# Four blocks of two whole steps per unit in an attention kernel with spiking gates, instead of five blocks of one and a half or two

## The chip, the cores and the metric

The kernel runs on one core of a Trainium2 chip. The metric is the time of one execution on the device, in microseconds (us); lower is better.

## What is computed

For each of 16 batches of 1024 tokens with 256 features, the reference computes (cut to what matters):

```python
xn = layernorm(x)
# attention: 16 heads of 16 features, keys and values are the queries
q = einsum('bnhd,hed->bnhe', xn.reshape(B, N, 16, 16), Wq)
attn = softmax(einsum('bnhe,bmhe->bhnm', q, q) * 4)
s = einsum('bhnm,bmhe->bnhe', attn, q).reshape(B, N, 256) @ Wp.T + bp
# feed-forward, five steps of a spiking neuron on its output
h = square(relu(xn @ W_fc.T))
y = h @ W_proj.T
g = silu(count_of_spikes(y) / 5)
out = x + s * g
```

## The kernel before

The scores of a batch are cut into units: four heads and 512 queries, eight units a batch. A unit has eight steps, one for each 128 keys; a step has two tiles of two heads each, so a unit has 16 tiles and a batch 128. For each tile TensorE (PE) makes the scores (`score_tile`, two products of 49 rows on the upper and the lower half of the array's rows), ScalarE takes the exponential into one of eight tiles of `e`, and PE later makes the weighted sums (`sums`): for a whole step four products of 32 columns that run beside each other, each in two passes of fp32. There are two score buffers in PSUM, so tile n waits for the exponential of tile n - 2.

The order of PE's work is written out by hand. `BLOCKS` cuts a unit's 16 tiles into blocks, and `TURNS` strings the blocks of a batch together. In each turn PE makes the sums of as many tiles as the block has, those that lie `LAG` tiles back, then the first two score tiles, then side work, then the third score tile; in a block of four, three fifths of the side work stand ahead of the third tile, two fifths behind it, and the fourth tile ends the turn. `sums` joins two neighbouring tiles into a whole step of 512 columns and makes what is left over as a half step of 256. With `LAG` 7 and blocks of 3, 4, 3, 3, 3, a block of three is one and a half steps.

The side work is everything else on PE: for the present batch the feed-forward layers FC and Y and the output projection PROJ, cut into pieces that work on one half of the rows each, so that two pieces run beside each other (12 pieces a group for FC, 96 for Y, 24 for PROJ); for the next batch whole groups on all rows: the transposes XT, the queries Q and the row constants C. `plan` deals them out to the turns: `stretches` cuts a batch's turns into four stages, `streams` names the groups of each stage and its lengths, `slot_starts` spreads the lengths over the turns, and `PLAIN` names the whole groups of stage 2, each with the stretch of 12 columns in which it stands and whether it takes that stretch's first or last turn. `BANK` says which of three PSUM banks a group uses; `bank_free` lets a group wait until the one before it in that bank has been emptied by VectorE (`x_split`, `q_split`, `c_rows`, `relu`, `y_out`, `add_bias`). An emptying of XT or Q is two VectorE operations, a high part and what is left.

VectorE, GpSimd and ScalarE work through lists of tasks of their own. Each task has a position in turns, partly from `plan`, partly written as numbers, some of them in the 40 turns of a middle batch and brought into a batch's own stages by `placed`; the list is sorted by it. Each engine runs its list strictly in that order, with semaphores between the engines. Batches 1 to 14 are a loop of two batches a pass; batch 0 and batch 15 are written out, and batch 15 has no next batch to prepare.

Of the kernel before, what the change touches and what calls it, by code (L numbers as in the profile page):

```python
# [38 lines left out]
ROUND = 2  # L39


LAG = 7
BLOCKS = {0: 3, 3: 4, 7: 3, 10: 3, 13: 3}
SHARE = [3, 4, 3, 3, 3]
TURNS = [(2 * TT * unit + at, length) for unit in range(UNITS) for at, length in BLOCKS.items()]
LAP = 2
AHEAD = 4
# [49 lines left out]
FC, Y, PROJ, XT, Q, C = "fc", "y", "proj", "xt", "q", "c"  # L97
# [29 lines left out]

def stretches(first, last):

    return (0, 4, 16, 29, 40) if first else (0, 9, 18, 27, 36) if last else (0, 9, 18, 31, 40)  # L130


def streams(first, last):


    early = [[(0, FC, k) for k in range(1, 8)] + [(-1, PROJ, 2), (-1, PROJ, 3)],
             [(0, FC, k) for k in range(8)] + [(-1, PROJ, 2)]]
    second = [[(0, Y, 0), (0, FC, 8), (0, Y, 1)], [(-1, PROJ, 3), (0, Y, 1), (0, Y, 0)]]
    if first:
        early = [[(0, FC, k) for k in range(AHEAD, KF)], [None] + [(0, FC, k) for k in range(AHEAD, KF - 1)]]  # L140
        second = [[(0, Y, 0), (0, FC, 8), (0, Y, 1)], [(0, FC, 7), (0, Y, 1), (0, Y, 0)]]
    return [(early, [12] * len(early[0])), (second, [60, 48]),
            ([[(0, FC, k) for k in range(9, 16)] + [(0, PROJ, 0), (0, PROJ, 1)], [(0, FC, k) for k in range(8, 16)] + [(0, PROJ, 0)]], [12] * 9),
            ([[(0, Y, 2), None if last else (1, FC, 0), (0, Y, 3)], [(0, PROJ, 1), (0, Y, 3), (0, Y, 2)]], [60, 48])]


def slot_starts(begin, end, lengths):


    share = [SHARE[i % len(BLOCKS)] for i in range(begin, end)]  # L150
    at, slot, starts = 0, begin, []
    for n, length in enumerate(lengths):
        upto = max(slot + 1, begin + round((at + length) / sum(lengths) * (end - begin)))
        own = share[slot - begin:upto - begin]
        starts += [(at + length * sum(own[:i]) / sum(own), slot + i) for i in range(upto - slot)]
        at, slot = at + length, upto
    return starts


def plan(first, last, exact):  # L160


    slots, ends = [[] for _ in TURNS], {}
    begins = stretches(first, last)
    for n, (pair, lengths) in enumerate(streams(first, last)):
        if not pair[0]:
            continue
        starts = slot_starts(begins[n], begins[n + 1], lengths)
        pieces = []
        for rows, groups in enumerate(pair):  # L170
            at = 0
            for group in groups:
                if group is None:
                    at += 12
                    continue
                kind = group[1]
                for i in range(PIECES[kind]):
                    pieces.append((at, rows, group, i))
                    at += COLUMNS[kind]
        opened = {pair[1][0]}  # L180
        for at, rows, group, i in sorted(pieces):
            kind = group[1]
            slot = [index for start, index in starts if start <= at + 1e-6][-1]
            own = [other for other in pieces if other[2] == group]
            later = group in opened or any(other[0] < at - COLUMNS[kind] * i for other in own if other[1] != rows)
            if exact:
                if i == PIECES[kind] - 1 and later:
                    slots[slot].append(group + (None, 0, True, True))
            else:
                slots[slot].append(group + (rows, i, not later, later))  # L190
            if i == PIECES[kind] - 1 and later:
                ends[group] = slot + 0.99
        if last:
            continue
        whole = []
        if n == 1:
            whole = [(XT, k, (6 if first else 10) + k) for k in range(2)]
        if n == 2:
            at = [[index for start, index in starts if 12 * half - 1e-6 <= start < 12 * half + 12 - 1e-6] for half in range(9)]
            whole = [(kind, k, at[half][which]) for kind, k, half, which in PLAIN]  # L200
        for kind, k, slot in whole:
            if not (exact and kind == C):
                slots[slot].append((1, kind, k, None, 0, True, True))
                ends[(1, kind, k)] = slot + 0.98
    if exact:
        for pieces in slots:
            pieces.sort(key=lambda piece: piece[2] if piece[1] == Y else 0)
    ahead = [(0, FC, k) for k in range(AHEAD)] if first else []
    for group in ahead:
        ends[group] = -1.0 + 0.1 * group[2]  # L210
    return ahead, slots, ends


def placed(first, last, at):

    usual, own = stretches(False, False), stretches(first, last)
    n = max(n for n in range(4) if usual[n] <= at)
    return own[n] + (at - usual[n]) * (own[n + 1] - own[n]) / (usual[n + 1] - usual[n])


class Signals:
# [51 lines left out]
def build(nc, x, wq_t, wq_e, wp_s, bp, wfc_t, wfc_rows, wproj_t, consts, q_scratch, c_scratch, q_own_scratch,  # L273
# [6 lines left out]
    with ctx:  # L280
# [277 lines left out]
        def _(pe):  # L558
            def run(s, exact):
# [174 lines left out]
                def body(b, parity, first, last):  # L734
# [47 lines left out]
                    for (at, length), pieces in zip(TURNS, slots):  # L782
                        if at >= LAG:
                            sums(b, at - LAG, at - LAG + length)
                        elif not first:
                            sums(b - 1, 2 * STEPS + at - LAG, 2 * STEPS + at - LAG + length)
                        score_tile(b, at)
# [11 lines left out]
                for (kind, k), free in zip(TAIL, ((s.y_set, B * 4), (s.s_set, (B - 1) * 4 + 2))):  # L799
                    if not exact:  # L800
                        pe.wait_ge(*free)
                        pe.wait_ge(s.res_set, (B - 1) * 8 + 6)
                        tail_pair(k, 0)
                sums(B - 1, 2 * STEPS - LAG, 2 * STEPS)
                for (kind, k), free in zip(TAIL, ((s.y_set, B * 4), (s.s_set, (B - 1) * 4 + 2))):
# [76 lines left out]
        def _(dve):  # L882
# [9 lines left out]
            def run(s, exact):  # L892
# [238 lines left out]
                def body(b, parity, first, last):  # L1131
# [3 lines left out]
                    tasks = []  # L1135

                    def usual(at):
                        return placed(first, last, at)
# [27 lines left out]
                        for k in range(2, 4):  # L1166
                            tasks.append((36.6 + (k - 2), spikes, (b, k, range(SPIKE_STEPS))))
                    if not last:
                        (stats_at, stats_by), (apply_at, apply_by) = ((0.6, 0.3), (3.0, 0.3)) if first else ((4.0, 0.5), (8.6, 0.4))
                        for t in range(TT):  # L1170
                            tasks.append((stats_at + stats_by * t, ln_stats, (b + 1, t)))
                            tasks.append((apply_at + apply_by * t, ln_apply, (b + 1, t)))
                    elif not exact:
                        tasks.append((usual(17.0), reduce_bounds, ()))
                        tasks.append((usual(24.0), set_flag, ()))
# [3 lines left out]
                    for unit in range(-1, UNITS - 1):  # L1179
                        of, which = (b, unit) if unit >= 0 else (b - 1, UNITS - 1)  # L1180
                        at = len(BLOCKS) * (unit + 1) + 1.4
                        if unit >= 0 or not first:
                            tasks.append((at, take_sums, (of, which)))
                            tasks.append((at + 0.01, normalise, (of, which)))
                            if which % 2:
                                wait_for = {-1: 1.1, 1: 0.8, 3: 3.9 if not last else 1.0, 5: 2.3}[unit]
                                tasks.append((at + wait_for, split_sums, (of, which // 2)))
                                tasks.append((at + wait_for + 0.01, turn_sums, (of, which // 2)))
                    for _, task, args in sorted(tasks, key=lambda task: task[0]):
# [17 lines left out]
        def _(pool):  # L1207
# [5 lines left out]
            def run(s, exact):  # L1213
# [51 lines left out]
                def body(b, parity, first, last):  # L1265
                    _, _, ends = plan(first, last, exact)
                    tasks = []
                    for (offset, kind, k), at in ends.items():
                        if kind == FC:
                            tasks.append((at, square_h, (b, k)))  # L1270
                        if kind == Q and not exact:
                            tasks.append((at, square_q, (b + 1, k)))
                    if not last:
                        tasks.append((2.8 if first else 8.6, inv_std, (b + 1,)))
                        tasks += [(len(BLOCKS) * (NG + g + 1) + 1.4, place_v, (b + 1, g)) for g in range(NG)]
                    elif not exact:
                        tasks.append((placed(first, last, 11.0), square_weights, ()))
                    for _, task, args in sorted(tasks, key=lambda task: task[0]):
                        task(*args)
# [41 lines left out]
```

## Time and profile before

| | |
|---|---|
| median of three runs | 2478.75 us (2477.44 to 2481.17) |
| span of the profiled execution | 2478.1 us |
| PE busy | 2409.4 us, 97% |
| ScalarE busy | 1998.7 us, 81% |
| VectorE busy | 1525.2 us, 62% |
| GpSimd busy | 728.3 us, 29% |

The span is the profiled execution's own time from its first to its last instruction; the median of the runs lies 0.65 us above it. A busy PE is not PE at its peak, because the ends of matmuls are modelled; what a turn costs is read from the starts of neighbouring rows.

### The profile page before, as it was taken

The page shows a single profiled execution, that of the slowest core. Times are in us where ns is not written, and L with a number is a line of the kernel's source. Part 1 is how long each engine was busy: PE and PEld are TensorE (multiplying, and loading weights), DVE is VectorE, ACT ScalarE, POOL GpSimd, SP SyncE. Part 2 cuts the span into 40 slices and gives each one's busy share as a digit, 9 for nine tenths or more (in the row PEclk, how much of TensorE's full clock was granted, in tenths as well). Part 3 has the DMA queues.
Part 4 walks back from the last instruction along what each step waited for, and adds up shares of the span by engine and source line. Part 5 has one row for each costly group of instructions (what it writes and reads, how often), then busy time and mean ns, then how long its engine had stood idle before and what let it go on. Part 6 is the DMA issues. An engine that isn't in the chain of part 4 may idle for free.

```text
span 2478.1 us, 67896 instructions
## 1 busy us (share of the span) xinstructions
PE 2409.4 (97%) x25556; PEld 1007.1 (41%) x25556; DVE 1525.2 (62%) x2579; ACT 1998.7 (81%) x2123; POOL 728.3 (29%) x681
## 2 busy tenths in 40 slices
PE   6999999999999999999999999999999999999996
PEld 2434344443444434344343444434444343443343
DVE  7356665566555676565666655665566765656664
ACT  3878888888888888888888888888888888888785
POOL 5123322233322233222333222333222332223420
PEclk8999999999999999999999999999999999999999
DMA  5021120201203011030211202112020110302100
GB/s 144 11 61 45 37 86 19 75 32 53 69 19 88 33 46 61 27 96 19 58 48 39 84 19 74 32 56 68 18 88 35 46 61 26 97 19 59 65 19 27
DMA packets 61645, 127.60 MB, mean 51 GB/s; under 512 B 15889, under 2 KB 17170, under 8 KB 58898
## 3 DMA queue, kind: packets, MB, share of 16 engines
q1 hardware_dynamic: 61042, 122.86, 15.9%
q8 instruction: 215, 3.52, 0.6%
q14 instruction: 100, 0.82, 0.1%
q10 hardware_dynamic: 288, 0.39, 0.1%
HBM read 89.11 MB, written 34.08 MB: 50 GB/s over the span
## 4 chain that ended last, share of the span: by engine, by line
PE 94%; DVE 2%; ACT 2%; issue 1%; DMA 0%; ACTq 0%; SPq 0%; POOL 0%; DVEq 0%; POOLq 0%
PE acc L668 39%; PE scores L695 22%; PE aux L581 14%; PE aux L572 13%; PE aux L587 2%; PE aux L563 2%; ACT e L868 2%; PE aux L637 2%; PE aux L649 1%; DMA q_scratch<-q_lo 0%; DVE cnt L996 0%; DMA const<-consts 0%; DVE h_t L984 0%; DVE acc_t L1030 0%; DVE r L978 0%
## 5 line engine op out<-in xcount | busy, mean ns | idle before, releaser
L868 ACT ACTIVATE e<-scores 128x1024 f32<-128x1024 f32 x2048 | 1956.7, 1025 | 427.5 <-PE scores L695 424.7
L668 PE MATMUL acc<-e,v_ones 128*32 128x512 f32 (+1 forms) x10240 | 1015.5, 514 | 7.3 <-issue 4.1
L695 PE MATMUL scores<-query_stack,key_stack 49*128 49x512 f16 x4096 | 693.0, 382 | 20.4 <-ACT e L868 16.1
L1244 POOL TENSOR_TENSOR r_squared<-r 128x512 f32<-128x512 f32 x256 | 268.6, 1049 | 902.3 <-DVE r L978 883.8
L668 PEld LDWEIGHTS acc<-e,v_ones 128*32 128x32 f32 x10240 | 267.5, 109 | 476.8 <-issue 356.7
L572 PE MATMUL aux<-xn_t,w_fc 64*128 64x512 f16 x3024 | 452.2, 377 | 2.7 <-DVE y_sb L959 1.8
L581 PE MATMUL aux<-w_proj,h_t 64*128 64x256 f16 x6144 | 436.0, 269 | 0.0
L695 PEld LDWEIGHTS scores<-query_stack,key_stack 49*128 49x128 f16 x4096 | 157.9, 94 | 593.6 <-ACT e L868 513.4
L581 PEld LDWEIGHTS aux<-w_proj,h_t 64*128 64x128 f16 x6144 | 333.3, 94 | 98.9
L1247 POOL TENSOR_TENSOR h_t<-r_squared,h_t 128x512 f16<-128x512 f32 x256 | 308.9, 1207 | 37.3 <-POOL r_squared L1244 1.7
L1009 DVE STREAM_TRANSPOSE acc_t<-acc 128x512 f32<-128x512 f32 x128 | 91.4, 714 | 309.4 <-PE acc L668 307.2
L572 PEld LDWEIGHTS aux<-xn_t,w_fc 64*128 64x128 f16 x3024 | 170.4, 95 | 166.7 <-issue 2.7
L996 DVE SCALAR_TENSOR_TENSOR cnt<-y_sb,cnt 128x512 f32<-128x512 f32 x256 | 224.3, 876 | 7.7
L978 DVE TENSOR_SCALAR r<-aux 128x512 f32<-128x512 f32 x254 | 173.1, 681 | 62.2 <-PE aux L572 61.3
L1232 POOL COPY v_ones<-x_tok 128x512 f32<-128x512 f32 x64 | 39.6, 621 | 574.7 <-PE acc L668 574.7
L984 DVE SCALAR_TENSOR_TENSOR h_t<-aux,r 128x512 f16<-128x512 f32 x256 | 177.0, 692 | 32.9 <-ACT r L846 6.5
L959 DVE TENSOR_SCALAR y_sb<-aux 128x512 f32<-128x512 f32 x64 | 41.2, 686 | 190.2 <-PE aux L581 190.2
L587 PE MATMUL aux<-w_p,res 64*128 64x256 f16 x1488 | 142.1, 269 | 0.0
L587 PEld LDWEIGHTS aux<-w_p,res 64*128 64x128 f16 x1488 | 106.4, 94 | 23.2
L1226 POOL TENSOR_TENSOR q_sq<-q_hi 128x512 bf16<-128x512 f16 x64 | 66.6, 1041 | 160.7 <-DVE q_hi L919 160.7
L919 DVE TENSOR_SCALAR q_hi<-aux 128x512 f16<-128x512 f32 x64 | 43.6, 682 | 101.9 <-PE aux L563 101.9
L945 DVE TENSOR_SCALAR xn_t<-aux 128x512 f16<-128x512 f32 x60 | 41.5, 691 | 91.8 <-PE aux L637 91.8
(74 smaller groups left out, 1064.6 us busy)
## 6 DMA issues: line engine op xcount, KB each, us to landing
key_stack<-q_scratch SPq DMA_DIRECT2D x381, 64.0 KB
query_stack<-q_scratch SPq DMA_DIRECT2D x381, 64.0 KB
x_tok<-x SPq DMA_DIRECT2D x16, 1024.0 KB, 4.9
x_out<-x SPq DMA_DIRECT2D x32, 512.0 KB, 3.8
out<-x_out SPq DMA_DIRECT2D x31, 512.0 KB, 2.7
q_scratch<-q_hi SPq DMA_DIRECT2D x32, 256.0 KB
q_scratch<-q_lo SPq DMA_DIRECT2D x32, 256.0 KB
query_stack<-c_scratch SPq DMA_DIRECT2D x128, 4.0 KB
```

The costliest lines, as they stand in the source:

```text
L572: return nc.tensor.matmul(bank[:, :], w_fc16[here, x, part, f * P:(f + 1) * P], xn_t16[parity][here, y, part, half * HALF:(half + 1) * HAL ...
L581: return nc.tensor.matmul(bank[:, t * D:(t + 1) * D], h_t16[here, x, f, col:col + P], w_proj16[here, y, f, :], start=begins and i == 0, st ...
L587: return nc.tensor.matmul(bank[:, t * D:(t + 1) * D], res16[here, x, half, pair, col:col + P], w_p16[here, y, pair, :], start=begins and i ...
L668: ins = nc.tensor.matmul(acc[STRIP * n:STRIP * (n + 1), cols], v_ones[:, j, G * g + n, :], e[:, tile, n % 2, cols], start=j == 0 and low = ...
L695: return nc.tensor.matmul(bank, key_stack[base:base + 49, at, j * P:(j + 1) * P], query_stack[base:base + 49, at, half * HALF:(half + 1) * ...
L868: nc.scalar.activation(e[:, tile % NE, :, :], scores[tile % 2][:, :, :], ACT.Exp, scale=4.0 if exact else SCORE_SCALE).then_inc(s.exp_done, 1)
L978: nc.vector.tensor_scalar(r[:, k % 2, :], bank[:, :], 0.0, 1.0 if exact else HS ** 0.5 / (XS * WS), ALU.max, ALU.mult).then_inc(s.relu_set, 1)
L984: nc.vector.scalar_tensor_tensor(h_t16[:, 0, k % KF, :], bank[:, :], HS ** 0.5 / (XS * WS), r[:, k % 2, :], ALU.mult, ALU.mult).then_inc(s ...
L996: nc.vector.scalar_tensor_tensor(cnt[:, k, :], y_sb[:, k % 2, :], thresholds[n], cnt[:, k, :], ALU.is_ge, ALU.add).then_inc(s.cnt_link, 1)
L1009: nc.vector.transpose(acc_t[:, :, :].rearrange("p c r -> p (c r)"), acc[:, :]).then_inc(s.acct_set, 1)
L1244: nc.gpsimd.tensor_tensor(r_squared[:, :], tile, tile, ALU.mult).then_inc(s.rsq_set, 1)
L1247: nc.gpsimd.tensor_tensor(h_t16[:, 1, f, :], r_squared[:, :], h_t16[:, 0, f, :], ALU.subtract).then_inc(s.h_set, 1)
```

## The change

Blocks of four tiles only, so that a unit is four turns of two whole steps and a batch has 32 turns. `LAG` becomes 8. The stages, the positions of the side work and the positions of the other engines' tasks are written for 32 turns; `placed` keeps its old scale of 40 for those given in it.

```diff
-LAG = 7
-BLOCKS = {0: 3, 3: 4, 7: 3, 10: 3, 13: 3}
-SHARE = [3, 4, 3, 3, 3]
+LAG = 8
+BLOCKS = {0: 4, 4: 4, 8: 4, 12: 4}
+SHARE = [1, 1, 1, 1]
+FORTIETHS = (0, 9, 18, 31, 40)
...
 def stretches(first, last):
 
-    return (0, 4, 16, 29, 40) if first else (0, 9, 18, 27, 36) if last else (0, 9, 18, 31, 40)
+    return (0, 3, 13, 24, 32) if first else (0, 7, 14, 21, 28) if last else (0, 7, 15, 25, 32)
...
-    return [(early, [12] * len(early[0])), (second, [60, 48]),
+    return [(early, [12 * len(early[0])]), (second, [60, 48]),
...
-            whole = [(XT, k, (6 if first else 10) + k) for k in range(2)]
+            whole = [(XT, k, (5 if first else 8) + k) for k in range(2)]
...
-    usual, own = stretches(False, False), stretches(first, last)
-    n = max(n for n in range(4) if usual[n] <= at)
+    own = stretches(first, last)
+    n = max(n for n in range(4) if FORTIETHS[n] <= at)
...
-                        (stats_at, stats_by), (apply_at, apply_by) = ((0.6, 0.3), (3.0, 0.3)) if first else ((4.0, 0.5), (8.6, 0.4))
+                        (stats_at, stats_by), (apply_at, apply_by) = ((0.5, 0.25), (2.4, 0.25)) if first else ((3.2, 0.4), (6.9, 0.32))
```

The other numbers that change are of the same kind as the last. These tables set the order and stay as they are:

```python
BANK = {FC: [k % KF % 3 for k in range(16)], Y: [1, 2, 1, 2], PROJ: [2, 0, 2, 0], XT: [0, 0, 2, 0], Q: [0, 2, 2, 1], C: [1, 0]}
PLAIN = [(XT, 2, 0, 0), (XT, 3, 1, 0), (Q, 0, 1, -1), (Q, 1, 3, 0), (Q, 2, 3, -1), (Q, 3, 5, 0), (C, 0, 5, -1), (C, 1, 7, 0)]
```

How it moves PE's instructions shows at two places in stage 2 of a middle batch. First the transposes XT 3 (`const,x_tok`) and the first queries Q 0 (`w_q16`), before; `aux0` to `aux2` are the three banks, and `xn_t` with `w_fc` is FC:

```order
L637 MATMUL aux0<-const,x_tok 128x128 [waits bounded_xn_set,bounded_hhi_set]
L637 MATMUL aux0<-const,x_tok 128x128 x3
L383 REGISTER_ALU
L695 MATMUL scores1<-query_stack,key_stack 128x512 [waits bounded_exp_done]
L695 MATMUL scores1<-query_stack,key_stack 128x512
L668 MATMUL acc<-e,v_ones 32x256 [waits bounded_exp_done]
...
L751 REGISTER_ALU
L563 MATMUL aux0<-xn_t0,w_q16 128x512 [waits bounded_xnt_set]
L563 MATMUL aux0<-xn_t0,w_q16 128x512 x2
```

and now:

```order
L573 MATMUL aux1<-xn_t1,w_fc 128x512
L752 REGISTER_ALU
L638 MATMUL aux0<-const,x_tok 128x128 [waits bounded_xn_set,bounded_hhi_set]
L638 MATMUL aux0<-const,x_tok 128x128 x3
L752 REGISTER_ALU
L564 MATMUL aux0<-xn_t0,w_q16 128x512 [waits bounded_xnt_set]
L564 MATMUL aux0<-xn_t0,w_q16 128x512 x2
L384 REGISTER_ALU
L696 MATMUL scores1<-query_stack,key_stack 128x512 [waits bounded_exp_done]
```

Between the two groups stood a score tile, a run of sums, two more score tiles and side work; now nothing does. Further on in the same stage stand Q 1 and Q 2, both in the bank `aux2`. Before, the first of them ends a turn, and the second has a turn of its own behind it:

```order
L563 MATMUL aux2<-xn_t0,w_q16 128x512 [waits bounded_xnt_set,bounded_hhi_set]
L563 MATMUL aux2<-xn_t0,w_q16 128x512 x2
L383 REGISTER_ALU
L695 MATMUL scores1<-query_stack,key_stack 128x512 [waits bounded_exp_done]
...
L563 MATMUL aux2<-xn_t0,w_q16 128x512 [waits bounded_xnt_set,bounded_qlo_set]
L563 MATMUL aux2<-xn_t0,w_q16 128x512 x2
```

and now, with Q 3 and C 0 (`q_sq,head_sum`) three turns later:

```order
L564 MATMUL aux2<-xn_t0,w_q16 128x512 [waits bounded_xnt_set,bounded_hhi_set]
L564 MATMUL aux2<-xn_t0,w_q16 128x512 x2
L564 MATMUL aux2<-xn_t0,w_q16 128x512 [waits bounded_xnt_set,bounded_qlo_set]
L564 MATMUL aux2<-xn_t0,w_q16 128x512 x2
...
L564 MATMUL aux1<-xn_t0,w_q16 128x512 [waits bounded_xnt_set,bounded_hhi_set]
L564 MATMUL aux1<-xn_t0,w_q16 128x512 x2
L650 MATMUL aux1<-q_sq,head_sum 16x512 [waits bounded_sq_set,bounded_qlo_set]
L650 MATMUL aux1<-q_sq,head_sum 16x512
```

The second group of each pair waits on the semaphore of VectorE's second operation on the first (`qlo_set`, or `xnt_set` for XT), as it did before; the turn between them is gone.

## Rows read from the trace of the kernel before

**Rows 1.** The page: busy engines, and the chain that ended last by engine.
```profile
PE 2409.4 (97%) x25556; PEld 1007.1 (41%) x25556; DVE 1525.2 (62%) x2579; ACT 1998.7 (81%) x2123; POOL 728.3 (29%) x681
...
PE 94%; DVE 2%; ACT 2%; issue 1%; DMA 0%; ACTq 0%; SPq 0%; POOL 0%; DVEq 0%; POOLq 0%
```
**Rows 2.** VectorE's reduction once a batch: in batch 1 (start, us), first and last start.
```profile
306.82 1.21 DVE L932 TENSOR_REDUCE c_min<-c_row 16x1 f32<-16x1024 f16 x1
...
L932 DVE TENSOR_REDUCE c_min<-c_row x16: 1207/1207/1208, 28.9 to 2262.8; 16x1 f32<-16x1024 f16 x16
```
**Rows 3.** Order of time, turns 5 and 6 of batch 5: start, us, engine, line [idle<-releaser].
```profile
814.55 1.50 PE L668 MATMUL acc<-e,v_ones 128*32 128x256 f32 x16
...
815.99 0.61 PE L695 MATMUL scores<-query_stack,key_stack 49*128 49x512 f16 x4
...
816.43 1.46 PE L572 MATMUL aux<-xn_t,w_fc 64*128 64x512 f16 x12
...
817.73 0.38 PE L695 MATMUL scores<-query_stack,key_stack 49*128 49x512 f16 x2
...
818.04 1.92 PE L668 MATMUL acc<-e,v_ones 128*32 128x512 f32 x16
...
819.89 0.60 PE L695 MATMUL scores<-query_stack,key_stack 49*128 49x512 f16 x4
...
821.40 0.10 PEld L695 LDWEIGHTS scores<-query_stack,key_stack 49*128 49x128 f16 x2 [0.53 <-ACT e L868]
...
821.63 0.81 PE L572 MATMUL aux<-xn_t,w_fc 64*128 64x512 f16 x5
...
822.31 0.10 PEld L695 LDWEIGHTS scores<-query_stack,key_stack 49*128 49x128 f16 x2 [0.37 <-ACT e L868]
...
822.64 0.64 PE L668 MATMUL acc<-e,v_ones 128*32 128x512 f32 x4
```
**Rows 4.** Groups of instructions by line and shape: sums on PE.
```profile
L668 PE MATMUL acc<-e,v_ones 128*32 128x512 f32 x6144 | 787.7, 600 | 5.9 <-DVE acc_t L1009 3.1 <-issue 2.7
...
L668 PE MATMUL acc<-e,v_ones 128*32 128x256 f32 x4096 | 321.4, 385 | 1.4 <-issue 1.4
```
**Rows 5.** Order of time, turn 11 of batch 5 and the next turn's start.
```profile
837.20 1.92 PE L668 MATMUL acc<-e,v_ones 128*32 128x512 f32 x16
...
842.45 0.64 PE L668 MATMUL acc<-e,v_ones 128*32 128x512 f32 x4
```
**Rows 6.** Order of time: XT 3 and its emptying, then Q 1, batch 5.
```profile
871.01 0.66 PE L637 MATMUL aux<-const,x_tok 128*128 128x128 f32 x4
871.60 0.39 PE L695 MATMUL scores<-query_stack,key_stack 49*128 49x512 f16 x2
871.70 0.69 DVE L945 TENSOR_SCALAR xn_t<-aux 128x512 f16<-128x512 f32 x1 [0.75 <-PE aux L637]
...
872.43 0.69 DVE L952 SCALAR_TENSOR_TENSOR xn_t<-aux,xn_t 128x512 f16<-128x512 f32 x1
...
882.83 0.82 PE L563 MATMUL aux<-xn_t,w_q 128*128 128x512 f16 x3
883.58 0.39 PE L695 MATMUL scores<-query_stack,key_stack 49*128 49x512 f16 x2
```
**Rows 7.** Order of time: Q 3 on PE and VectorE's first operation on it, batch 5.
```profile
893.69 0.82 PE L563 MATMUL aux<-xn_t,w_q 128*128 128x512 f16 x3
...
896.14 0.65 DVE L919 TENSOR_SCALAR q_hi<-aux 128x512 f16<-128x512 f32 x1
```
**Rows 8.** PE gaps in batch 15; stretches: us, five engines busy, granted clock, DMA, GB/s.
```profile
2303.81 1.73 PE L668 MATMUL acc<-e,v_ones 128*32 128x512 f32 x8 [2.73 <-issue]
...
2377.08 1.47 PE L572 MATMUL aux<-xn_t,w_fc 64*128 64x512 f16 x12 [1.85 <-DVE y_sb L959]
...
2303.80:2307.20 3.40, 3.39 (x18) 0.80 (x20) 0.00 (x0) 1.08 (x2) 0.00 (x0) 0.54 0.44 118
2374.00:2377.40 3.40, 1.55 (x16) 0.32 (x10) 3.23 (x9) 2.47 (x3) 0.00 (x0) 1.00 0.04 14
```

More of the change, by code:

```diff
@@ L141, in streams @@
         second = [[(0, Y, 0), (0, FC, 8), (0, Y, 1)], [(0, FC, 7), (0, Y, 1), (0, Y, 0)]]
-    return [(early, [12] * len(early[0])), (second, [60, 48]),
-            ([[(0, FC, k) for k in range(9, 16)] + [(0, PROJ, 0), (0, PROJ, 1)], [(0, FC, k) for k in range(8, 16)] + [(0, PROJ, 0)]], [12] * 9),
+    return [(early, [12 * len(early[0])]), (second, [60, 48]),
+            ([[(0, FC, k) for k in range(9, 16)] + [(0, PROJ, 0), (0, PROJ, 1)], [(0, FC, k) for k in range(8, 16)] + [(0, PROJ, 0)]], [108] if last else [12] * 9),
             ([[(0, Y, 2), None if last else (1, FC, 0), (0, Y, 3)], [(0, PROJ, 1), (0, Y, 3), (0, Y, 2)]], [60, 48])]
@@ L214, in placed @@
 def placed(first, last, at):
-    usual, own = stretches(False, False), stretches(first, last)
-    n = max(n for n in range(4) if usual[n] <= at)
-    return own[n] + (at - usual[n]) * (own[n + 1] - own[n]) / (usual[n + 1] - usual[n])
+    own = stretches(first, last)
+    n = max(n for n in range(4) if FORTIETHS[n] <= at)
+    return own[n] + (at - FORTIETHS[n]) * (own[n + 1] - own[n]) / (FORTIETHS[n + 1] - FORTIETHS[n])
 class Signals:
@@ L1185, in body @@
                             if which % 2:
-                                wait_for = {-1: 1.1, 1: 0.8, 3: 3.9 if not last else 1.0, 5: 2.3}[unit]
+                                wait_for = {-1: 0.9, 1: 0.65, 3: 3.1 if not last else 0.8, 5: 1.85}[unit]
                                 tasks.append((at + wait_for, split_sums, (of, which // 2)))
@@ L1273, in body @@
                     if not last:
-                        tasks.append((2.8 if first else 8.6, inv_std, (b + 1,)))
+                        tasks.append((2.2 if first else 6.9, inv_std, (b + 1,)))
                         tasks += [(len(BLOCKS) * (NG + g + 1) + 1.4, place_v, (b + 1, g)) for g in range(NG)]
```

## Prediction

> **What bounds the kernel now.** The page first [rows 1]: TensorE is busy for 97% of the span, ScalarE for 81%, VectorE for 62%, and the chain that ended last is 94% PE. The program is a line of PE work, so the question is what sets the pace of that line from turn to turn. A middle batch takes 150.46 us: from batch 1 to batch 14 the same VectorE reduction moves from 306.82 to 2262.84 us, which is 13 batches [rows 2].
>
> The order of time of two neighbouring turns shows the pace [rows 3]. A turn of three starts at 814.55 and the next at 818.04: 3.49 us, and PE waits for nothing in it. Then a turn of four lasts to 822.64: 4.60 us. In it the weight loads of the third and fourth score tile stood idle for 0.53 and 0.37 us until an exponential had ended. A score tile needs the exponential of the tile two before it (two score buffers), so in a turn of four, tile 2 waits for tile 0's and tile 3 for tile 1's. The reader is to see that a turn of four has a floor of 4.60 us, set by ScalarE, with room in it of 0.69 us for side work after the third score tile (from 821.63, where its side work began, to some 822.32). Six of the eight turns of four in each middle batch take this 4.60 us.
>
> **The change, part by part.**
>
> *Sums.* Now 6144 instructions of 512 columns and 4096 of 256 [rows 4], in five runs a unit; then 8192 of 512 columns in four. Two whole steps take 1.85 us (818.04 to 819.89), one and a half 1.44 (814.55 to 815.99): 0.41 to 0.43 us a half step, so the columns cost the same whole or halved. What goes is one run a unit: some 0.15 us left in a run beside its columns, and about 0.1 us of the 0.31 between the last score tile and the run (817.73 to 818.04), together 0.25 us. 128 runs fewer would give 32 us. The Trainium skill, TensorEngine Tiling (Array Packing), Key Properties, says that changing the tiling mode drains TensorE; by that rule alone the sum would be 2478 - 32 = 2446 us. The rows agree that a switch costs, and go against the result: a turn of four ends by an exponential, not by PE.
>
> *Turns.* All 32 turns of a batch are now of four. At the floor they take 32 x 4.60 = 147.2 us. On top comes what doesn't fit into the room behind the third tile:
> - Transposes (XT) in turns 8, 9 and 15. Turn 11 of the kernel before holds what turns 8 and 9 will hold, and takes 837.20 to 842.45 = 5.25 us [rows 5]: 0.65 each, about as much in turn 15: 1.95. An XT group thus costs 0.69.
> - The second C group in turn 23: some 0.4, estimated.
> - Turns with 16 pieces of FC put four on one half of the rows behind the third tile (12 pieces of FC run from 816.43 to 817.73, two at a time, 0.216 us a pair; 4 x 0.216 = 0.86 against 0.69): 0.17 in four turns. With smaller excesses elsewhere, and second halves that follow their first halves within a turn: 1.35 in all, estimated.
>
> *Three collisions.* Stage 2 had 13 turns for nine stretches of side work, and has 10. Its table places XT 3 and Q 0, Q 1 and Q 2, Q 3 and C 0 in the first and last turn of a stretch; with one turn to a stretch each pair now stands in one turn, back to back (turns 16, 18, 21), and each pair has the same PSUM bank. The second of a pair waits until VectorE has emptied the bank. PE takes its work in order, so two score tiles, and with them ScalarE, wait behind it. The price stands in the rows of before [rows 6]: XT 3 begins at 871.01, VectorE reads the bank from 871.70 and ends at 872.43 + 0.69 = 873.12; without a wait PE went on at 871.60. That is 1.52 us, and with the signal and the switch not yet paid some 1.65. A Q group's two VectorE operations are of the same form and length (the first took 0.65 [rows 7]). Below: 1.4, the two operations alone. Above: 3.3, if VectorE comes late, as it did where it finished split sums first and took up Q 3 only at 896.14, though PE had begun that group at 893.69 [rows 7]. I take 1.65, as VectorE has nothing else between the two of each pair in the new order, and the split sums have moved further ahead of Q 3. A Q group costs 0.86 (0.75 from its start at 882.83 to the next tile, 0.1 to enter), 0.65 behind another whole group; C 0.43. Behind the third tile stand four pieces of FC (0.43), then:
>  turn 16: 0.43 + 0.69 + 1.65 + 0.65 - 0.69 = 2.73
>  turn 18: 0.43 + 0.86 + 1.65 + 0.65 - 0.69 = 2.90
>  turn 21: 0.43 + 0.86 + 1.65 + 0.43 - 0.69 = 2.68
>  together 8.3 us.
>
> *Other engines.* Their tasks keep their order almost everywhere; the positions are those of before times 0.8. The waits that grow, if any, are in the three turns above. Loads of the next batch's stacks follow the last C group, which is now in turn 23 of 32 rather than 28 of 40: nine turns, over 40 us, remain. Cost zero; if that cover failed, the first score tile of a batch would be late.
>
> **Sum.** 147.2 + 1.95 + 0.4 + 1.35 + 8.3 = 159.2, plus 0.2 for the loop's branch, which is in the measured batch: 159.4 against 150.46, so +8.95 a batch. Fourteen middle batches and batch 0, which has the same three pairs: 15 x 8.95 = 134. The last batch has no pairs: zero. 2478 + 134 = 2612 us of span; the median of the runs stands 0.6 above this span. **Predicted: 2613 us**, 5.4% slower.
>
> **Rivals.**
> - *The clock falls too.* After a PE gap of 2.73 us the granted clock was 0.54 in the next stretch; after a gap of 1.85 us it stayed at 1.00 [rows 8]. The new gaps, 1.4 to 1.7 us, are nearer the second, but come 45 times. At 0.54 over a stretch of 3.4 us like that one PE loses 0.46 x 3.4 = 1.6 us, of which the floor of the turn behind hides some 0.3: 45 x 1.3 = 58, so 2671 us. It decides if the granted clock falls in turns 16 to 22.
> - *The bank waits cost nothing*, because VectorE is through before PE gets there. Then 45 x 1.65 = 74 less: 2539 us, slower still, by what the whole groups and the uneven pieces add. Against it: nothing stands between the two groups of a pair.
> - *Faster.* Side work fits into the room, the pairs too, and what shows is the saving of runs: 2446 us, as above. It would need the exponentials' waits to hold all whole groups. Against it: turn 11 of before, 0.65 us over the floor with one of them [rows 5].
> - *VectorE late at the pairs*, at 3.3 us for one pair in three: 15 x 1.65 = 25 more, 2638 us. It counts as the upper end of the forecast's own range.
>
> **Chances.** Forecast 0.77 (2595 to 2640), clock 0.11, bank waits hidden 0.08, faster 0.04. The range runs from 2585 to 2668: the forecast with its bounds, and most of the clock's case. A measurement of this kernel can tell some 0.2% from no change. Faster by more: 0.04; within: 0.01; slower: 0.95.
>
> **What would show it.** Middle batches near 159.4 us; most turns at 4.60 us; PE gaps of about 1.5 us before Q 0, Q 2 and C 0, released by VectorE's second operation; 8192 sums instructions with no 256-column form; the clock at 1.00 between the first and the last batch. Middle batches below 154 us, or no such gaps, would make the prediction wrong; so would a clock that falls there.

## The result, and the profile after

The changed kernel takes 2634.7 us (median of four runs, 2632.88 to 2636.13) against 2479.5 for the kernel before: ratio 1.0628, 95% interval 1.0613 to 1.0643. It is slower by 155 us. The forecast was 2613 us, 22 too low; its range held the result. The page of the kernel after: the span, and the lines that answer to [rows 1].

```profile
span 2634.3 us, 63800 instructions
...
PE 2463.2 (94%) x23508; PEld 945.7 (36%) x23508; DVE 1498.6 (57%) x2579; ACT 1988.6 (75%) x2123; POOL 719.1 (27%) x681
...
PE 81%; DVE 8%; ACT 6%; issue 4%; DMA 0%; ACTq 0%; SPq 0%; DVEq 0%; POOL 0%; POOLq 0%
```

The chain was 94% PE before and is 81% now; VectorE has 8% of it, up from 2%. The work of VectorE has not grown (1525 us before, 1499 now), so more of its work has others waiting for it. VectorE's reduction once a batch, in batch 1, then first and last start of all sixteen, and the group of sums, which has one form now:

```profile
324.50 1.21 DVE L933 TENSOR_REDUCE c_min<-c_row 16x1 f32<-16x1024 f16 x1
...
L933 DVE TENSOR_REDUCE c_min<-c_row x16: 1207/1207/1208, 28.7 to 2413.9; 16x1 f32<-16x1024 f16 x16
```
```profile
L669 PE MATMUL acc<-e,v_ones 128*32 128x512 f32 x8192 | 988.0, 600 | 4.1 <-issue 4.1
```

From 324.50 to 2413.89 are 13 batches of 160.72 us, 10.26 more than the 150.46 of [rows 2]. Which waits end on PE shows in the waits of the kernel after (engine, tile and line, what ended the wait; total us, times, longest):

```profile
PE aux L564 <- DVE q_lo L922: 22.7, 15, 1.5
...
PE aux L564 <- DVE xn_t L953: 22.7, 15, 1.5
...
PE aux L650 <- DVE q_lo L922: 22.6, 15, 1.5
```

These are the three pairs: 45 waits of 1.5 us, one of each kind in every batch but the last, 68 us in all. The order of time shows the second pair, Q 1 and Q 2 in turn 18 of batch 5, with VectorE's two operations between them (start, us, engine, line, operation; idle time in brackets):

```profile
933.24 1.92 PE L669 MATMUL acc<-e,v_ones 128*32 128x512 f32 x16
...
936.84 0.60 PE L573 MATMUL aux<-xn_t,w_fc 64*128 64x512 f16 x4
937.37 0.82 PE L564 MATMUL aux<-xn_t,w_q 128*128 128x512 f16 x3
...
938.23 0.69 DVE L920 TENSOR_SCALAR q_hi<-aux 128x512 f16<-128x512 f32 x1 [3.52 <-PE aux L564]
938.95 0.69 DVE L922 SCALAR_TENSOR_TENSOR q_lo<-aux,q_hi 128x512 f16<-128x512 f32 x1
939.70 0.82 PE L564 MATMUL aux<-xn_t,w_q 128*128 128x512 f16 x3 [1.51 <-DVE q_lo L922]
940.45 0.39 PE L696 MATMUL scores<-query_stack,key_stack 49*128 49x512 f16 x2
940.77 1.50 PE L669 MATMUL acc<-e,v_ones 128*32 128x512 f32 x12
```

PE is through with Q 1 at 938.19, VectorE starts on the bank at once and ends at 939.64, and Q 2 starts at 939.70. The turn takes 940.77 - 933.24 = 7.53 us. In the same way every turn of the 14 middle batches was timed from its run of sums to the next; here are medians, beside the prediction's terms (us in a middle batch):

| term | forecast | measured |
|---|---|---|
| 32 turns at the floor | 147.2 | 147.26 (4.602 each) |
| XT in turns 8, 9, 15 (5.25 each) | 1.95 | 1.95 |
| C 1 in turn 23 (5.08) | 0.4 | 0.48 |
| pairs in turns 16, 18, 21 (7.36, 7.53, 7.31) | 8.3 | 8.39 |
| uneven pieces, mostly in turns 0 to 6 | 1.35 | 1.69 |
| a wait in turn 3 (5.55) | 0 | 0.78 |
| the loop's branch | 0.2 | 0.19 |
| sum | 159.4 | 160.74 |

The granted clock between the first and the last batch (the stretch; its length; busy time of PE, PEld, DVE, ACT, POOL; the clock; DMA):

```profile
62.00:2455.00 2393.00, 2274.54 (x21851) 870.53 (x21845) 1356.74 (x2340) 1839.77 (x1962) 639.90 (x614) 1.00 0.16 47
```

It is 1.00, though PE waits three times a batch. One line of the table was in no term of the forecast. Turn 3 of batch 5, in order of time:

```profile
857.76 2.10 DVE L997 SCALAR_TENSOR_TENSOR cnt<-y_sb,cnt 128x512 f32<-128x512 f32 x3
...
859.78 0.68 DVE L979 TENSOR_SCALAR r<-aux 128x512 f32<-128x512 f32 x1
860.57 0.69 DVE L985 SCALAR_TENSOR_TENSOR h_t<-aux,r 128x512 f16<-128x512 f32 x1
861.32 1.04 PE L573 MATMUL aux<-xn_t,w_fc 64*128 64x512 f16 x8 [0.86 <-DVE h_t L985]
```

FC 5 goes into the bank that FC 2 had. VectorE empties FC 2 at L979 and L985, but first makes the last three spike operations on the third Y group of the batch before (L997, 2.10 us), and PE waits 0.86 us. In the last batch the same order makes PE wait 3.19 us.

### The profile page after: what moved, and what is told of

It is laid out like the page before. It is cut to its first block, busy times and chain, and to the rows that moved or that the text cites. A ratio compares the mean times of both kernels' runs of the same rounds, so it can differ in the third digit from the quotient of the medians.

```text
span 2634.3 us, 63800 instructions
## 1 busy us (share of the span) xinstructions
PE 2463.2 (94%) x23508; PEld 945.7 (36%) x23508; DVE 1498.6 (57%) x2579; ACT 1988.6 (75%) x2123; POOL 719.1 (27%) x681
## 4 chain that ended last, share of the span: by engine, by line
PE 81%; DVE 8%; ACT 6%; issue 4%; DMA 0%; ACTq 0%; SPq 0%; DVEq 0%; POOL 0%; POOLq 0%
PE acc L669 34%; PE scores L696 19%; PE aux L582 12%; PE aux L573 10%; ACT e L869 6%; PE aux L564 2%; PE aux L588 2%; PE aux L638 1%; DVE q_lo L922 1%; DVE acc_t L1031 1%; DVE q_hi L920 1%; DVE r L979 1%; DVE cnt L997 1%; DVE acc_t L1029 1%; PE aux L650 1%
## 5 line engine op out<-in xcount | busy, mean ns | idle before, releaser
L669 PE MATMUL acc<-e,v_ones 128*32 128x512 f32 x8192 | 988.0, 600 | 4.1 <-issue 4.1
L696 PE MATMUL scores<-query_stack,key_stack 49*128 49x512 f16 x4096 | 738.5, 384 | 42.7 <-ACT e L869 23.1
L573 PE MATMUL aux<-xn_t,w_fc 64*128 64x512 f16 x3024 | 498.5, 378 | 14.9 <-DVE h_t L985 14.9
L582 PE MATMUL aux<-w_proj,h_t 64*128 64x256 f16 x6144 | 462.2, 269 | 1.8 <-issue 1.8
L582 PEld LDWEIGHTS aux<-w_proj,h_t 64*128 64x128 f16 x6144 | 340.9, 94 | 111.9 <-issue 2.2
L669 PEld LDWEIGHTS acc<-e,v_ones 128*32 128x32 f32 x8192 | 214.2, 109 | 453.7 <-issue 413.5
L1248 POOL TENSOR_TENSOR h_t<-r_squared,h_t 128x512 f16<-128x512 f32 x256 | 297.0, 1160 | 37.4 <-POOL r_squared L1245 1.7
L979 DVE TENSOR_SCALAR r<-aux 128x512 f32<-128x512 f32 x254 | 173.2, 682 | 114.7 <-PE aux L573 114.2
L985 DVE SCALAR_TENSOR_TENSOR h_t<-aux,r 128x512 f16<-128x512 f32 x256 | 177.0, 692 | 33.1 <-ACT r L847 6.7
L997 DVE SCALAR_TENSOR_TENSOR cnt<-y_sb,cnt 128x512 f32<-128x512 f32 x256 | 189.1, 739 | 8.2
L588 PE MATMUL aux<-w_p,res 64*128 64x256 f16 x1488 | 158.6, 269 | 0.0
```

Source lines behind the costliest of these rows:

```text
L573: return nc.tensor.matmul(bank[:, :], w_fc16[here, x, part, f * P:(f + 1) * P], xn_t16[parity][here, y, part, half * HALF:(half + 1) * HAL ...
L582: return nc.tensor.matmul(bank[:, t * D:(t + 1) * D], h_t16[here, x, f, col:col + P], w_proj16[here, y, f, :], start=begins and i == 0, st ...
L588: return nc.tensor.matmul(bank[:, t * D:(t + 1) * D], res16[here, x, half, pair, col:col + P], w_p16[here, y, pair, :], start=begins and i ...
L669: ins = nc.tensor.matmul(acc[STRIP * n:STRIP * (n + 1), cols], v_ones[:, j, G * g + n, :], e[:, tile, n % 2, cols], start=j == 0 and low = ...
L696: return nc.tensor.matmul(bank, key_stack[base:base + 49, at, j * P:(j + 1) * P], query_stack[base:base + 49, at, half * HALF:(half + 1) * ...
L979: nc.vector.tensor_scalar(r[:, k % 2, :], bank[:, :], 0.0, 1.0 if exact else HS ** 0.5 / (XS * WS), ALU.max, ALU.mult).then_inc(s.relu_set, 1)
```

## The experiments

**The pairs taken apart.** In the kernel after, the second group of each pair gets a turn of its own, and the banks of Q and C are dealt out anew so that neighbours differ.

```diff
-BANK = {... Q: [0, 2, 2, 1], C: [1, 0]}
+BANK = {... Q: [1, 2, 0, 1], C: [2, 0]}
-PLAIN = [(XT, 2, 0, 0), (XT, 3, 1, 0), (Q, 0, 1, -1), (Q, 1, 3, 0), (Q, 2, 3, -1), (Q, 3, 5, 0), (C, 0, 5, -1), (C, 1, 7, 0)]
+PLAIN = [(XT, 2, 0, 0), (XT, 3, 1, 0), (Q, 0, 2, 0), (Q, 1, 3, 0), (Q, 2, 4, 0), (Q, 3, 5, 0), (C, 0, 6, 0), (C, 1, 7, 0)]
```

> The changed kernel with the three pairs of whole groups taken apart: in a middle batch XT 3 stands in turn 16, Q 0 in 17, Q 1 in 18, Q 2 in 19, Q 3 in 21 and C 0 in 22, each in a bank that is free there. Theory (a wait for the shared bank): the turns at 7.36, 7.53 and 7.31 us are gone; instead turns with one group cost 5.2 to 5.4 us, and 5.0 where little FC stands beside it: 4.1 us over the floor of 4.60 in place of 8.4, so 15 x 4.3 = 64 us less, 2571 us. Rival (VectorE as a whole is late, and the place does not matter): PE waits of about 1.5 us reappear before other groups and the time stays above 2615 us.

2568.75 us, ratio 1.0369 (1.0351 to 1.0386). The three waits are gone, and 66 us with them. Turns 16 to 22 now hold one whole group each, turn 20 none: 5.25, 5.41, 5.41, 4.98 (turn 19), 4.60, 5.41, 5.19 us. The pairs' 8.39 us over the floor fell to 4.0, which is what these whole groups cost when none waits for its bank.

**The spike operations behind FC 2.** In the kernel after, one position on VectorE's list.

```diff
-... (3.3, spikes, (b - 1, 2, (2, 3, 4))), ...
+... (4.0, spikes, (b - 1, 2, (2, 3, 4))), ...
```

> The changed kernel with one VectorE task moved: the last three spike levels of the batch before go from position 3.3 to 4.0 (of 40), which puts them behind the emptying of FC 2 again, as they stood in the kernel before. Theory (they hold up the bank that FC 5 wants): turn 3 of a middle batch falls from 5.55 us to some 4.7, 14 x 0.85 = 12 us less, and a few more in the last batch: 2615 to 2622 us. Rival (the split sums ahead of both hold it up): turn 3 falls by less than 0.3 us and the time stays above 2628 us.

2621.75 us, ratio 1.0581 (1.0563 to 1.0598): 13 us less. Turn 3 takes 4.78 instead of 5.55, and 14 x 0.78 = 10.9 of the 13 are that. The last batch gained only 0.6: its wait there fell from 3.19 to 1.38 us, and turns 3 and 4 from 14.23 to 12.00 together, but turn 30 grew from 4.60 to 6.29, as the granted clock fell there. Another 1.5 us lie in batch 0, where the moved task does not stand: in the kernel after the clock was low there from 59.0 us on for a stretch, and in this run it was not.

**Both.** The two edits above together.

> The changed kernel with the pairs apart and the spike levels moved. If the two causes are independent, the gains add up: 2634 - 64 - 15 = 2555 us, still 76 us above the kernel before, which the floor of 4.60 us a turn would hold.

2556.05 us, ratio 1.0320 (1.0303 to 1.0337). The gains add up: 66 + 13 = 79, and 78.65 was measured. A middle batch takes 155.57 us; ten of its 32 turns stand at 4.60 and six more within 0.1 of it. So the turns with more than fits into the room, with no new wait on PE left, still cost half of the loss: 155.57 - 150.46 = 5.1 of 10.3 us.

**The pairs in the kernel before.** If the pairs cost what the forecast says, they should do it there too, where turns of three stand around them.

```diff
-PLAIN = [... (Q, 0, 1, -1), (Q, 1, 3, 0), (Q, 2, 3, -1), (Q, 3, 5, 0), (C, 0, 5, -1), ...]
+PLAIN = [... (Q, 0, 1, 0), (Q, 1, 3, 0), (Q, 2, 3, 0), (Q, 3, 5, 0), (C, 0, 5, 0), ...]
```

> The kernel before with nothing changed but the pairs: Q 0, Q 2 and C 0 are put into the turn of XT 3, Q 1 and Q 3, so that each stands right behind the group that holds its bank. Theory: each pair costs the wait of 1.65 us and, as its turn has no room left while the turn it came from is left at its own floor, some 0.2 us more: 15 x 5.6 = 84 us, 2562 us. Rival (the wait lies beside other work): less than 20 us more, below 2500 us.

2601.14 us (one run): 39 us over the expectation. The first two pairs cost 1.9 us each, as expected. The third, Q 3 with C 0, cost 3.4 in its own turn and 1.0 in the next (medians). So it was tried in two parts.

**The first two pairs alone**, in the kernel before:

```diff
-PLAIN = [... (Q, 0, 1, -1), (Q, 1, 3, 0), (Q, 2, 3, -1), ...]
+PLAIN = [... (Q, 0, 1, 0), (Q, 1, 3, 0), (Q, 2, 3, 0), ...]
```

> Only XT 3 with Q 0 and Q 1 with Q 2 are put into one turn each, in the kernel before; Q 3 and C 0 stay apart. Theory (in e3_pairs the pair of Q 3 and C 0 alone met a late VectorE, and the half clock behind it): two pairs of +1.9 us each in 15 batches, 57 us, so about 2536 us; granted clock 1.00 in the middle batches, each gap about 1.5 us. Rival (every pair brings the clock down, or the extra 39 us are spread over all three pairs): 2562 us, half clock in the middle batches.

2535.42 us, ratio 1.0222 (1.0205 to 1.0239). The waits, and the granted clock over the middle batches:

```profile
PE aux L563 <- DVE xn_t L952: 22.7, 15, 1.5
PE aux L563 <- DVE q_lo L921: 22.7, 15, 1.5
```
```profile
300.00:2300.00 2000.00, 1941.34 (x20757) 812.76 (x20751) 1214.66 (x2075) 1610.62 (x1712) 574.96 (x544) 1.00 0.16 50
```

**The third pair alone**, in the kernel before:

```diff
-PLAIN = [... (C, 0, 5, -1), ...]
+PLAIN = [... (C, 0, 5, 0), ...]
```

> Only Q 3 and C 0 are put into one turn, in the kernel before. Theory: VectorE does the split sums first, PE waits about 2.8 us, the granted clock falls to half in the next stretch, and the sums run of that stretch takes 3.29 instead of 1.50 us: as in e3_pairs 3.44 + 1.0 = 4.4 us in 15 batches, 67 us, so about 2545 us. Rival (the clock falls only because three waits come close to each other): gap as long, clock 1.00, about 1.8 us less a batch, 2518 us.

2551.49 us, ratio 1.0288 (1.0271 to 1.0305): one pair costs 71 us here, where two others cost 55. Order of time in batch 5, then two stretches of it:

```profile
909.67 1.53 DVE L1030 SCALAR_TENSOR_TENSOR acc_t<-scaled_t,acc_t 128x512 f16<-128x512 f32 x1
...
910.01 0.82 PE L563 MATMUL aux<-xn_t,w_q 128*128 128x512 f16 x3
...
911.23 1.30 DVE L1039 STREAM_TRANSPOSE res<-acc_t 128x512 f16<-128x512 f16 x2
912.46 0.65 DVE L919 TENSOR_SCALAR q_hi<-aux 128x512 f16<-128x512 f32 x1
913.15 0.69 DVE L921 SCALAR_TENSOR_TENSOR q_lo<-aux,q_hi 128x512 f16<-128x512 f32 x1
...
913.89 0.60 PE L649 MATMUL aux<-q_sq,head_sum 128*16 128x512 bf16 x2 [3.06 <-DVE q_lo L921]
...
914.74 3.35 PE L668 MATMUL acc<-e,v_ones 128*32 128x512 f32 x16
...
918.03 0.82 PE L695 MATMUL scores<-query_stack,key_stack 49*128 49x512 f16 x4
```
```profile
909.00:913.50 4.50, 1.83 (x13) 0.51 (x9) 4.40 (x6) 1.94 (x2) 1.81 (x3) 1.00 0.00 0
913.50:917.00 3.50, 3.11 (x17) 0.79 (x20) 1.02 (x2) 1.02 (x1) 0.73 (x1) 0.73 0.21 33
```

VectorE is busy with the split sums (L1030, L1039) when Q 3 is ready, as it was in [rows 7], so PE waits 3.06 us instead of 1.5. Then the granted clock falls to the lower of its two levels, 1.2 GHz, for part of the next stretch (mean 0.73), and a run of sums takes 3.35 us instead of 1.92 (the 1.50 in the expectation belongs to a shorter run). The longer wait and the clock were the missing part of the run before.

But the clock does not fall each time. Batch 2 has the same wait, and the stretch behind it stays at 1.00:

```profile
448.90 0.60 PE L649 MATMUL aux<-q_sq,head_sum 128*16 128x512 bf16 x2 [3.06 <-DVE q_lo L921]
...
449.75 1.92 PE L668 MATMUL acc<-e,v_ones 128*32 128x512 f32 x16
```
```profile
448.90:452.40 3.50, 3.50 (x27) 0.92 (x27) 1.34 (x2) 1.38 (x2) 0.87 (x2) 1.00 0.29 61
```

It was the same in batch 1; in the twelve batches from 3 to 14 the clock fell. Turns 25 and 26 together take 8.44 us in the kernel before, 11.95 here in batches 1 and 2, and 13.3 to 14.5 in the others. An estimate from these turns: some 50 of the 71 us are the wait, and some 21 the clock.

**A light ScalarE.** To see whether the floor of 4.60 us is ScalarE's, the exponential is taken for 256 of the 512 columns of each half; the other 256 keep a 1.0 that GpSimd writes once. The weighted sums, and the output with them, are not the reference's then. First the kernel before (GpSimd's lines left out):

```diff
-nc.scalar.activation(e[:, tile % NE, :, :], scores[tile % 2][:, :, :], ACT.Exp,
+nc.scalar.activation(e[:, tile % NE, :, 0:HALF // 2], scores[tile % 2][:, :, 0:HALF // 2], ACT.Exp,
```

> The kernel before with the exponentials taken on half of the columns of each tile (the other half of the tiles of e is set to one at the start, which adds some us there; the output of half the queries is not the reference's). PE's work is the same. Theory (the turns of four end by ScalarE, the turns of three by PE): the eight turns of four of a batch fall from 4.60 us to PE's own 4.15 to 4.6, some 2.8 us a batch: about 2435 us. Rival (no turn ends by ScalarE): 2478 us or a few more.

2432.32 us, ratio 0.9813 (0.9784 to 0.9841), a gain of 46 us. A turn of four, which took 4.60 us in [rows 3], in batch 5 (its start, and the next turn's):

```profile
786.48 1.92 PE L668 MATMUL acc<-e,v_ones 128*32 128x512 f32 x16
...
790.61 1.50 PE L668 MATMUL acc<-e,v_ones 128*32 128x512 f32 x16
```

It takes 4.13 us. Turns of three, at 3.5, mostly did not change. Then the same edit on the version with both mends:

> The changed kernel with the pairs apart, the spike levels moved, and the exponentials on half of the columns as in the run beside it. Theory (ScalarE's floor keeps the saved runs of sums from showing): all 32 turns fall to PE's own work, 146 to 148 us a batch rather than 155.5, about 2415 us, and so 10 to 30 us less than the kernel before with the same halved exponentials. Rival (turns of four are slower on PE itself): it stays slower than the kernel before with halved exponentials.

2433.34 us, ratio 0.9817 (0.9788 to 0.9845). The ten turns that stood at 4.60 us fell to between 3.91 and 4.47, and 123 us went against the same version with full exponentials, so that floor was ScalarE's. But it came no lower than the kernel before with the same edit, where 10 to 30 us less were expected. One batch of each, the kernel before with light exponentials and then the mended version:

```profile
778.49:925.94 147.45, 147.41 (x1604) 62.38 (x1602) 94.42 (x160) 74.17 (x133) 44.37 (x42) 1.00 0.17 53
```
```profile
778.49:926.50 148.01, 147.26 (x1474) 60.70 (x1472) 93.66 (x160) 75.04 (x132) 44.41 (x42) 1.00 0.17 52
```

PE is full in both. Time on PE was counted from each matmul's start to the next one's, over 12 middle batches. The sums take 60.61 us a batch in the first and 59.41 in the second: the saving of eight runs is 1.20 us, 0.15 a run. It is given back by scores (32.20 to 32.84), FC (20.11 to 20.53) and PROJ (6.93 to 7.74), 1.87 in all. PE's waits before these in the mended version come to 0.05, 0.30 and 0.37 us a batch, 0.7 together (in the other version 0.04). The rest, some 1.2 us, has no wait in it; that it comes from more and shorter groups (scores in 96 groups a batch for 90, FC in 51 for 45) is likely but was not tested by itself.

## Why the prediction came out as it did

- **The floor** held to 0.06 us a batch: 32 times 4.60, set by ScalarE, as the lighter exponentials showed. "Most turns at 4.60 us" came out as 13 of 32, with six more within 0.1 of it.
- **The three pairs** held: 1.5 us on each wait, 8.39 us in the three turns against 8.3. Taking them apart gave back 66 us, and two of them put into the kernel before cost 55. These waits are less than half of the loss, because the whole groups in these turns cost 4.0 of the 8.39 even with no wait.
- **Whole groups elsewhere** (XT 1.95, C 0.48) held.
- **"Other engines. Their tasks keep their order almost everywhere ... Cost zero"** is the step that failed. The old positions are written in fortieths and brought over by stage, and the first stage shrank from nine turns to seven. The spike operations at 3.3 thus land at 3.3 x 7/9 = 2.57, ahead of the emptying of FC 2 at the end of turn 2, where before 3.3 lay behind it. It cost 0.78 us in each of 14 batches. Moving that one task took off 13 us, some 11.5 of them by the task itself, of the 22 by which the forecast was low.
- **The uneven pieces** were sized too small: 1.69 us a batch instead of 1.35, 5 us in all.
- **Batches 0 and 15** were off in opposite directions, and by luck their errors partly cancel. Batch 0 cost 6.4 us instead of 8.95. In the kernel before, PE waits there for VectorE and the clock is at half behind it; the kernel after does not have this wait:

```profile
147.43 2.79 PE L668 MATMUL acc<-e,v_ones 128*32 128x512 f32 x16 [3.15 <-DVE acc_t L1009]
```

  Turns 3 and 4 of batch 0, at 6.38 and 5.71 us, took part of that back. Batch 15 cost 5.5 (162.05 us from 156.57) instead of zero: turn 3, with the wait of 3.19 us, takes 8.86, and the last turn 7.60 with the clock at half.
- **The saving of runs** was put at 0.25 us a run, hidden on PE. Measured on PE it is 0.15. The Trainium skill, TensorEngine Tiling (Array Packing), Key Properties, says that changing the tiling mode drains TensorE. The 0.15 us a run agrees with that, though no run here parts the switch from the rest of a run's start. The rival that went by it alone, 2446 us, fell: ScalarE ends the turns.
- **The clock's fall** in turns 16 to 22 did not come. That rival's mechanism is real all the same: it came in the kernel before with the third pair, behind waits of some 3 us, in 12 of 14 middle batches.
- **VectorE late at the pairs** did not come: none of the 45 waits was longer than 1.5 us, as the split sums stood further ahead. In batch 5 of the kernel after they end at 946.87, and VectorE is idle when Q 3 comes:

```profile
945.57 1.30 DVE L1040 STREAM_TRANSPOSE res<-acc_t 128x512 f16<-128x512 f16 x2
...
954.96 0.69 DVE L920 TENSOR_SCALAR q_hi<-aux 128x512 f16<-128x512 f32 x1 [1.41 <-PE aux L564]
```

No version here with the full exponentials beats the kernel before. With both mends the change is still 3.2% slower.

## What to carry to other kernels

Before merging turns, compare each turn's side work with the room that its slower engine leaves, and look for two groups of one bank that now stand back to back: on an engine that works in order, such a pair costs the whole emptying, and everything behind it waits too. When hand-written positions are scaled, list every pair of tasks on each engine whose order flips; one flip here cost 0.78 us a batch, some 7% of the total loss. A saving on one engine does not show while another engine sets the floor: eight runs of sums fewer saved 1.2 us a batch on PE, while ScalarE ended the turns. And when ScalarE was made light, the time was no better than that of the kernel before made light in the same way, as PE, then full in both, gave the saving back elsewhere.

## What the runs showed of the hardware

The waits of 1.5 us at the pairs did not change the granted clock: it stayed at 1.00 behind all 45 in the kernel after, three times a batch, and behind all 30 in the kernel before with two pairs. Longer waits brought it down often, but not always. Behind 3.06 us, in the kernel before with the third pair, it fell in 12 of 14 middle batches; behind 2.83 us, with all three pairs, in 10 of 14. In the last batch of the kernel after it fell at waits of 2.29 and 3.19 us, and in the last batch of the version with the pairs apart at one of 3.38 but not at one of 2.81. It also fell at 2605 us in the kernel after, where PE waited 0.91 and 0.52 us just before. So the length of the last wait does not settle by itself whether the clock falls; what else does was not tested.

One long wait cost more than two of 1.5 us, 71 us against 55, only because of the clock: in the two batches in which the clock stayed, the long wait cost 3.5 us, and the two short ones cost 3.8 a batch. Order of time in the last batch of the kernel after:

```profile
2474.60 1.04 PE L573 MATMUL aux<-xn_t,w_fc 64*128 64x512 f16 x8 [3.19 <-DVE h_t L985]
...
2477.81 2.52 PE L669 MATMUL acc<-e,v_ones 128*32 128x512 f32 x16
```
